# Output gates computed inside the recurrence's chunks, and the output stage as one pipeline of 64 heads

## The edit

In the first 12 of the 16 chunks, block 0 makes four heads' gates of one piece (chunks 0 to 3 piece 3, then piece 2, then piece 1). TensorE runs eight float32 products of 512 columns in place of the three of `keep_awake`; ScalarE applies the sigmoid out of PSUM; SyncE stores each head's gates to DRAM, and loads the gate weights in two halves per chunk, the second into a buffer that is free only after the chunk's first products. The state reads of block 1 wait for the stores that leave from their buffers. Chunks 12 to 14 keep the three products. The output stage becomes one unrolled loop over 64 heads, with two buffers each for outputs, gates and base; the gates are loaded. The token columns are now the stationary operand of the projection and Wo the moving one, in four products of 256 columns; the result comes out tokens by features, and neither the copy nor the transposes are needed. VectorE's three operations per head become two.

```diff
+    gate_d = dram("gate_d", (NCH - 1, 128, H * CH))
...
+        XG = take(2 * CH).rearrange("p (k n) -> p k n", k=2)
+        WGA = take(2 * 2 * DH).rearrange("p (c n) -> p c n", c=2)
         assert pos[0] <= XNT_AT, (pos[0], XNT_AT)
+        WGB = G2[:, 0:2 * 2 * DH].rearrange("p (c n) -> p c n", c=2)
+        GST = [STR[:, 0].rearrange("k g v -> k (g v)"), STR[:, 1].rearrange("k g v -> k (g v)"), G0[:, 1], G0[:, 0]]
...
-        GATE = take(H * CH).rearrange("p (h n) -> p h n", h=H)
+        GATEf = [take(H * CH)]
         WO = take(H * D).rearrange("p (h d) -> p h d", h=H)
-        OCf = take(CH * H)
-        OC = OCf.rearrange("v (l h b t) -> v h b l t", h=H, b=B, t=BL)
-        BASEC = take(4 * D).rearrange("p (q d) -> p q d", q=4)
+        OCf = [take(CH * H)]
+        BASEC = take(2 * 4 * D).rearrange("p (s q d) -> p s q d", s=2, q=4)
         SQO = take(2 * CH).rearrange("p (s n) -> p s n", s=2)
         RSTD = take(2 * CH).rearrange("p (s n) -> p s n", s=2)
         NRM = take(2 * CH).rearrange("p (s n) -> p s n", s=2)
-        AFF = take(2 * CH).rearrange("p (s n) -> p s n", s=2)
         Z = take(2 * CH).rearrange("p (s n) -> p s n", s=2)
-        YT = take(2 * CH).rearrange("p (c n) -> p c n", c=2)
         centre = take(128)
+        OCf.append(take(CH * H))
+        GATEf.append(take(H * CH))
         assert pos[0] <= XNT_AT
+        OC = [x.rearrange("v (l h b t) -> v h b l t", h=H, b=B, t=BL) for x in OCf]
+        GATE = [x.rearrange("p (h n) -> p h n", h=H) for x in GATEf]
...
+            wg_v = wgT.rearrange("(c p) n -> p c n", p=128)
+            xn_v = xnT_d.rearrange("p (k b n) -> p k b n", k=2, b=B)
+
+            def load_xg(col):
+                sp.dma_start(XG.rearrange("p k (b n) -> p k b n", b=B), xn_v[:, :, :, bass.ds(col, 128)]).then_inc(xg_in, 16)
+
+            def load_wga(q):
+                sp.dma_start(WGA, wg_v[:, :, DH * 4 * q:DH * (4 * q + 2)]).then_inc(wga_in, 16)
+
+            load_xg(128 * (NCH - 1) + HALO)
+            load_wga(0)
+
+            def load_outputs(c):
+                sp.dma_start(OCf[c % 2].rearrange("v (s x) -> v s x", s=4), o_d[4 * c:4 * c + 4].rearrange("s v l x -> v s (l x)")).then_inc(oc_in[c % 2], 16)
+
+            def chunk(n, i, c, nxt, nxt2, early):
+                if early:
+                    it, q = early
+                    sp.wait_ge(corr_full, n * 9 + 2)
+                    sp.dma_start(WGB, wg_v[:, :, DH * (4 * q + 2):DH * (4 * q + 4)]).then_inc(wgb_in, 16)
+                    for k in range(4):
+                        sp.wait_ge(early_gate, n * 4 + k + 1)
+                        lo = CH * (4 * q + k)
+                        sp.dma_start(gate_d[bass.ds(it, 1), :, lo:lo + CH].rearrange("c v x -> (c v) x"), GST[k]).then_inc(early_stored[k], 16)
+                        if k == 1:
+                            load_wga((q + 1) % 4)
+                    if q == 3:
+                        load_xg(it * -128 + (128 * (NCH - 2) + HALO))
...
+            sp.wait_ge(xg_in, 16 * (NCH - 1) + 16)
+            sp.wait_ge(wga_in, 16 * (NS - 4) + 16)
+
+            def load_base(c):
+                sp.dma_start(BASEC[:, c % 2], base_d.rearrange("(b c t) d -> c t b d", b=B, c=NCH)[c]).then_inc(base_in[c % 2], 16)
+
+            def load_gates(c):
+
+                sp.dma_start(GATEf[c % 2], gate_d[NCH - 1 - c]).then_inc(gate_in[c % 2], 16)
+
+            load_outputs(1)
+            load_gates(1)
+            load_base(0)
+            load_base(1)
+            for c in range(NCH):
+                if c + 2 < NCH:
+                    sp.wait_ge(cen_psum, c * H + H)
+                    load_outputs(c + 2)
+                    sp.wait_ge(gated, c * H + H)
+                    load_gates(c + 2)
                 for q in range(4):
-                    sp.wait_ge(fin, c * 4 + q + 2)
-                    sp.dma_start(out[bass.ds(c * 128 + T * q, 128), :], BASEC[:, q, :]).then_inc(out_stored, 16)
-                sp.wait_ge(out_stored, c * 64 + 64)
-                sp.dma_start(BASEC[:, :, :], base_d.rearrange("(b c t) d -> c t b d", b=B, c=NCH)[bass.ds(c + 1, 1)].rearrange("c t b d -> (c t) b d")).then_inc(base_in, 16)
-            for q in range(4):
-                sp.wait_ge(fin, (NCH - 1) * 4 + q + 2)
-                sp.dma_start(out[(NCH - 1) * 128 + T * q:NCH * 128 + T * q, :], BASEC[:, q, :]).then_inc(out_stored, 16)
+                    sp.wait_ge(fin, c * 4 + q + 1)
+                    sp.dma_start(out[c * 128 + T * q:c * 128 + T * q + 128, :], BASEC[:, c % 2, q, :]).then_inc(out_stored, 16)
+                if c + 2 < NCH:
+                    sp.wait_ge(out_stored, c * 64 + 64)
+                    load_base(c + 2)
...
                 def state_copy(s):
                     act.wait_ge(tr_psum, n * 16 + s + 1)
+                    if early and s < 2:
+                        act.wait_ge(early_stored[s], n * 16 + 16)
                     nc.scalar.copy(STR[:, s % 2].rearrange("k g v -> k (g v)"), bank(6)).then_inc(tr_ready, 1)
...
+                    if m == 0 and early:
+                        for k in range(4):
+                            act.wait_ge(early_psum, n * 4 + k + 1)
+                            if k == 2:
+                                act.wait_ge(r_stored, n * 128 + 64)
+                            nc.scalar.activation(GST[k], bank(6 + k % 2), ACT.Sigmoid).then_inc(early_gate, 1)
...
-            def project_out(c, more):
-                for h in range(H + 4 if more else H + 1):
...
+            for g in range(NCH * H + 1):
+                if g < NCH * H:
+                    act.wait_ge(cen_psum, g + 1)
+                    nc.scalar.activation(SQO[:, g % 2, :], bank(g % 3), ACT.Square).then_inc(squared, 1)
+                j = g - 1
+                if j >= 0:
+                    act.wait_ge(var_psum, j + 1)
+                    if j >= 2:
+                        act.wait_ge(normed, j - 1)
+                    nc.scalar.activation(RSTD[:, j % 2, :], bank(4 + j % 2), ACT.Abs_reciprocal_sqrt, bias=eps[:, 1:2], scale=1.0 / DH).then_inc(rstd, 1)
...
-            with dve.Fori(0, NCH) as c:
-                for h in range(H + 2):
...
+
+            def add_base(c):
+
+                dve.wait_ge(base_in[c % 2], 16 * (c // 2) + 16)
+                dve.wait_ge(y_step, c * H + H)
                 for q in range(4):
-                    dve.wait_ge(yt_psum, c * 4 + 2 * (q // 2) + 2)
-                    tt(BASEC[:, q, :], bank(4 + q // 2)[:, D * (q % 2):D * (q % 2 + 1)], BASEC[:, q, :], ALU.add).then_inc(fin, 1)
+                    acc = BASEC[:, c % 2, q, :]
+                    tt(acc, bank(6 + q // 2)[:, D * (q % 2):D * (q % 2 + 1)], acc, ALU.add).then_inc(fin, 1)
+
+            for g in range(NCH * H + 1):
+                if g >= H + 2 and g % H == 2:
+                    add_base(g // H - 1)
+                if g < NCH * H:
+                    dve.wait_ge(rstd, g + 1)
+                    if g >= 2:
+                        dve.wait_ge(gated, g - 1)
+                    nc.vector.scalar_tensor_tensor(NRM[:, g % 2, :], bank(g % 3), LNG, RSTD[:, g % 2, :], ALU.mult, ALU.mult).then_inc(normed, 1)
+                j = g - 1
+                if j >= 0:
+                    c, h = divmod(j, H)
+                    dve.wait_ge(normed, j + 1)
+                    if c == 0 and h % 4 == 0:
+                        dve.wait_ge(gate_ready, h // 4 + 1)
+                    elif c > 0 and h == 0:
+                        dve.wait_ge(gate_in[c % 2], 16 * ((c - 1) // 2) + 16)
+                    if j >= 2:
+                        dve.wait_ge(y_step, j - 1)
+                    nc.vector.scalar_tensor_tensor(Z[:, j % 2, :], NRM[:, j % 2, :], LNB, GATE[c % 2][:, h, :], ALU.add, ALU.mult).then_inc(gated, 1)
+            add_base(NCH - 1)
...
+                def early_gates():
+
+                    for k in range(4):
+                        if k == 0:
+                            pe.wait_ge(xg_in, early[0] * 16 + 16)
+                            pe.wait_ge(wga_in, n * 16 + 16)
+                        else:
+                            if k == 2:
+                                pe.wait_ge(wgb_in, n * 16 + 16)
+                            if k >= 2:
+                                pe.wait_ge(early_gate, n * 4 + k - 1)
+                        w = (WGA, WGB)[k // 2]
+                        for kt in range(2):
+                            ins = mm(bank(6 + k % 2), w[:, kt, DH * (k % 2):DH * (k % 2 + 1)], XG[:, kt, :], start=(kt == 0), stop=(kt == 1))
+                        ins.then_inc(early_psum, 1)
...
-                    if m == 0 and nxt:
+                    if m == 0 and early:
+                        early_gates()
+                    elif m == 0 and nxt:
                         keep_awake(3)
...
-            def project_out(c, more):
-                for h in range(H + 4):
...
             pe.wait_ge(centre_ready, 1)
             pe.wait_ge(ld_wo, 16)
-            with pe.Fori(0, NCH - 1) as c:
```

(99 more changed lines are left out.)

20 lines of the change are left out of this document (removed).

## The computation

```python
xn = _layernorm(x)
...
o = _recurrence(q, k, v, a, beta)
mu = o.mean(-1, keepdims=True)
var = ((o - mu) ** 2).mean(-1, keepdims=True)
o = (o - mu) * lax.rsqrt(var + 1e-05) * ln_g + ln_b
g = jax.nn.sigmoid(xn @ Wg.T).reshape(B_, T_, H, DV)
o = (o * g).reshape(B_, T_, H * DV)
return o @ Wo.T
...
x = x + attention(xn) + ffn(xn)
```

## The kernel as it stood

| what | value |
|---|---|
| median of 3 runs | 2566.15 us (2565.31 to 2570.42) |
| span of the profiled execution | 2570.0 us |
| busy in the span: TensorE, VectorE, ScalarE, GpSimd | 85%, 75%, 50%, 23% |
| output stage, first centring product to the end | 2229.9 to 2570.0 us |
| VectorE L1226, one operation of 128x512 | 0.69 us |
| VectorE L1232 and L1241, one operation of 128x512 | 0.54 and 0.69 us |
| ScalarE L879 and L885, one activation of 128x512 | 0.60 and 0.69 us |

### Its profile

How to read it: one execution, slowest core, us unless ns; L and a number is a source line. 1 busy time by engine, 2 the same in 40 slices (tenths; PEclk the granted TensorE clock), 3 DMA queues, 4 the chain that set the end, 5 groups by cost and what they waited for, 6 DMA issues and landing times.

```text
span 2570.0 us, 60812 instructions
## 1 busy us (share of the span) xinstructions
PE 2189.9 (85%) x21482; PEld 1615.4 (63%) x21482; DVE 1919.8 (75%) x4383; ACT 1284.1 (50%) x2748; POOL 578.0 (22%) x577
## 2 busy tenths in 40 slices
PE   7999999999957878878887887887788786799998
PEld 4445888888846667657666666766666664344343
DVE  4222999999968889888888988988888898633324
ACT  3000778777735445445445445544544544335443
POOL 0000354444432222222222222222222222200000
PEclk9999999999968888898889889888988988899999
DMA  6000477766696455555555556555555556310210
GB/s 247 9 8 14 162 265 267 269 252 248 240 333 203 158 185 187 170 192 186 166 193 181 187 173 196 183 172 194 180 187 172 181 186 218 145 66 17 82 69 21
DMA packets 211155, 434.45 MB, mean 169 GB/s; under 512 B 47152, under 2 KB 160552, under 8 KB 181720
## 3 DMA queue, kind: packets, MB, share of 16 engines
q1 hardware_dynamic: 207880, 420.24, 47.2%
q10 hardware_dynamic: 2976, 10.72, 1.1%
q0 software_dynamic: 48, 0.16, 0.0%
HBM read 295.13 MB, written 136.98 MB: 168 GB/s over the span
## 4 chain that ended last, share of the span: by engine, by line
PE 50%; DVE 23%; issue 13%; ACT 12%; DMA 1%; DVEq 1%; ACTq 1%; POOL 0%; POOLq 0%; SPq 0%
PE PS L1432 11%; DVE arena L1013 9%; ACT arena L800 5%; PE PS L1573 4%; PE PS L1378 4%; PE PS L1305 3%; PE PS L1420 3%; PE PS L1407 3%; PE PS L1471 3%; DVE arena L1047 3%; PE PS L1459 3%; DVE arena L1104 2%; PE PS L1328 2%; ACT arena L805 2%; PE PS L1559 2%
## 5 line engine op out<-in xcount | busy, mean ns | idle before, releaser
L1328 PE MATMUL PS<-arena 128*128 x2048 | 463.6, 386 | 1.8 <-DVEq L998 0.9
L1013 DVE SCALAR_TENSOR_TENSOR arena<-PS,SM,arena 128x256 f32<-128x256 f32 x1152 | 452.8, 479 | 15.5 <-ACT arena L670 15.5
L1328 PEld LDWEIGHTS PS<-arena 128*128 128x128 f32 x2048 | 383.4, 188 | 82.1 <-DVE arena L1013 6.5
L1432 PE MATMUL PS<-arena 128*128 128x128 f32 x1920 | 336.3, 329 | 77.1 <-ACT arena L805 76.2
L1432 PEld LDWEIGHTS PS<-arena 128*128 128x128 f32 x1920 | 285.0, 228 | 119.7 <-ACT arena L805 99.3
L578 POOL TENSOR_TENSOR arena<-arena 128x256 f32<-128x256 f32 x128 | 114.6, 896 | 1068.8 <-DVE arena L1119 1068.8
L800 ACT ACTIVATE arena<-arena 128x128 f32<-128x128 f32 x960 | 302.0, 395 | 0.0
L670 ACT ACTIVATE arena<-PS,SM 128x256 f32<-128x256 f32 x384 | 209.5, 564 | 89.3 <-PE PS L1328 84.3
L814 ACT COPY arena<-PS 128x256 f32<-128x256 f32 x240 | 89.5, 373 | 272.0 <-PE PS L1432 271.2
L826 ACT COPY arena<-PS 128x512 f32<-128x512 f32 (+1 forms) x188 | 91.0, 521 | 244.9 <-PE PS L1459 244.6
L1420 PE MATMUL PS<-ident,arena 128*128 128x128 f32 x960 | 180.0, 319 | 23.3 <-ACT arena L800 21.6
(11 more groups left out here) (134 smaller groups left out, 3598.2 us busy)
## 6 DMA issues: line engine op xcount, KB each, us to landing
arena<-g_d SPq DMA_DIRECT2D x126, 1024.0 KB, 5.1
arena<-vas_d SPq DMA_DIRECT2D x124, 384.0 KB, 3.2
vas_d<-arena SPq DMA_DIRECT2D x32, 1024.0 KB, 11.4
kq_d<-arena SPq DMA_DIRECT2D x8, 4096.0 KB, 11.5
arena<-kq_d SPq DMA_DIRECT2D x14, 2048.0 KB, 8.0
arena<-beta_d SPq DMA_DIRECT2D x8, 2048.0 KB, 9.2
kb_d<-arena SPq DMA_DIRECT2D x8, 2048.0 KB, 10.3
vas_d<-arena SPq DMA_DIRECT2D x8, 2048.0 KB, 12.4
```

Of the source, the lines that this page charges most:

```text
L1013: nc.vector.scalar_tensor_tensor(acc, raw[:, :, i:i + PT_], CW[:, w, i, hh:hh + 1], acc, ALU.mult, ALU.add).then_inc(job_free if i == TAPS ...
L1328: ins = mm(dst.rearrange("p (b n) -> p b n", b=B), W4[:, w, kt, DH * h:DH * (h + 1)], XNT[:, kt, :, bass.ds(c * PT_ + (HALO - halo), halo ...
L1432: ins = mm(bank(7)[:, 128 * gi:128 * (gi + 1)].rearrange("v (l x) -> v l x", l=NB), STR[:, s % 2, gi, :], KQ[d][:, :, p0:p0 + 2].rearrange ...
```

## On the chip

Run time went down by 2.4%.

The changed kernel takes 2507.97 us, the median of 4 runs (2504.3 to 2510.36), against 2566.26 us for the kernel before; the ratio is 0.9758, with a 95% interval of 0.9743 to 0.9773. That is 58 us less. In the profiled executions the span fell from 2570.0 to 2508.6 us, 61.4 us.

What follows compares the result with a forecast made beforehand. The prediction took TensorE to set the pace of the output stage: 2566 us, less 109 there, plus 58 for gates in twelve chunks, gives 2515 us, between 2490 and 2541.

Steps and rivals of the forecast that it cites:

- large term: Output stage: taking the gate products out of the loop brings it from 340 to 231 us, 109 us less.
- second term: Twelve chunks: the gates made there cost 4.6 to 5 us each, 58 us in all.
- nothing restarts between pieces: Output stage: 64 heads run on at 3.43 us each, with about 6 us of filling and 5 us of tail once.
- The token-stationary projection: Output stage: the projection still streams 1,024 columns per head, so 3.43 us a head remain.
- the sixteen passes end 4 us later than the six had: Block 0 of twelve chunks: five passes at the low clock, eleven at 0.43 us, ending near 1518.9.
- the last sigmoid: Twelve chunks: ScalarE's last sigmoid before the copy adds some 0.5 us.
- The chunk that was read: Twelve chunks: priced from one where VectorE's values were ready at 1513.45 and TensorE was already 1.4 us late.
- I see nothing that absorbs this.: Twelve chunks: transposes, copy and corrections follow in order, so the full 4.6 to 5 us delay counts in each.
- The gate stores and SyncE's waits I expect mostly hidden.: Twelve chunks: storing gates and SyncE's waits were expected to add little; no size was given.
- strongest way to slower: Twelve chunks: low clock through all 16 passes plus 2 us for weight load or SyncE queue, 2577 us; slower 0.05.

## Review

### Why the prediction was right, and which of its steps were not

The prediction was 2515 us, faster by 51; 2508 us was measured, faster by 58. Its large term, 109 us off the output stage, was right in size and cause (109.8 measured). Its second term, 58 us for the gates in the chunks, came out near the measured 48 partly by luck, as the reasoning behind it failed in three places.

**The main cause: the gate products left a stage that TensorE bounds.** The prediction read a head of the output stage as 5.15 us of TensorE's passes with nothing else in the chain of waits, took off the 1.72 us of gate products, and made 231 us of the 340. The stage took 230.3 us. With the gate products put back as products that nobody reads, and all else as changed, it took 311.4 us and the kernel 2593.6, more than before the change. So 81 of the 110 us are the gate products. The other 29 lie mostly at the three ends of pieces. The prediction had them in its sum (through the 340 us) and gave no reason but that nothing restarts between pieces, which is the smaller part: with the pieces run one after the other again the stage was only 3.7 us longer. By the trace of the kernel before, 9.1 us at each end went to a table load, the sigmoids, the copies and the transposes back, and all of these are gone; no run put them back alone. VectorE's two operations in place of three are not on the steady chain of waits, before or after.

**The token-stationary projection.** It was taken to stream as many columns and so to cost as much time. It took 1.73 us a head, before 1.72. Right: twice as many weight loads stayed hidden, at 0.19 us each beside passes of 0.215.

**The price in the chunks: 58 us predicted; 48 measured in the two traces, 45.8 of it in the twelve chunks; little of it comes from where the prediction put it.** The prediction let the sixteen passes end 4 us later than the six had, added 0.5 us for the last sigmoid, and took the sum twelve times.

- *The chunk that was read was not the common one.* The prediction took its times from the ninth chunk, where the keep-awake products ended 1.4 us after VectorE's values were ready, and so saw no slack. That chunk is the first of a group of four, and its first state update starts about 2 us later than elsewhere (7.0 us into the chunk, against 5.0). Only the fifth and the ninth chunk had no slack; in the first TensorE waited 1.4 us for VectorE, and in the other nine 2.1. In the three chunks that begin a group the change did cost what was predicted or more, 5.1, 5.5 and 6.9 us; in the other nine it cost 3.1 us on average. This is the seventh chunk before the change:

```profile
1322.65 4.54 PE L1500 MATMUL PS<-arena,ident 128*128 128x512 f32 x6
...
1329.25 0.43 PE L1459 MATMUL PS<-ident,arena 128*128 128x128 f32 x2 [2.06 <-DVE arena L1159]
```

  The keep-awake products ended at 1327.2 and the transposes waited another 2.06 us for VectorE.
- *"I see nothing that absorbs this."* With sixteen passes that nobody reads in place of six, and no gates, the kernel took 2468.4 us; with six such passes and no gates 2458.9 us. That is 9.6 us for twelve chunks, not 58, and nearly all of it in the three that begin a group. The first copy behind the passes was 2.0 us late in the common chunk, and the chunk was hardly longer (92.2 us against 92.1). The granted clock of the chunk rose from 0.87 to 0.91: of its two levels, 2.4 and 1.2 GHz, it spent about 17 us at the lower one and not 24. The sixteen products of the corrections right behind the copy took 0.67 us and not 1.14, and a group of eight products some 8 us later 1.16 and not 1.99: the longer unbroken work of block 0 repaid most of what it delayed.
- *"The gate stores and SyncE's waits I expect mostly hidden."* The stores are: with the second weight half loaded ahead of the keys, seven chunks with all stores and sigmoids took 92.0 to 92.6 us. The load of the second weight half was not hidden. It was issued behind 1 MB of keys, and TensorE waited for it in the middle of the gates, 7.5 us over the whole kernel. Issued ahead of the keys in nine of the twelve chunks, it landed sooner (a median of 3.4 us after its issue and not 5.3) and made the kernel 17.7 us faster (2490.3 us), more than twice all these waits together. The Trainium skill, "DMA: Bandwidth & Descriptors", section "Queues, rings and completion order", says that each DMA engine takes its descriptors in ring order. The two times to landing fit that, but the earlier load was also issued nearly 2 us earlier, and no run separates the two.

**What made short waits dear is the clock.** Sixteen passes in one piece, nobody reading them and no gates made: 2468.4 us. The same with a hole of 0.90 us after the eighth pass, and still no gate transfers in the chunks: 2521.9 us (its runs spread from 2500 to 2532), about 50 us for 11 us of holes. VectorE's work was the same and ScalarE's grew by 10.8 us in all, mostly the two short copies that make the hole; TensorE needed 45.4 us more for the same instructions, and its time at the low clock in the twelve chunks went from 223 to 340 us. Chunks with the identical hole took 99.1 us at a clock of 0.83 or 92.8 at 0.91. The Trainium skill, "TensorE: Matmul & The Clock Gate", section "HAM oscillation — how this bites in real kernels", describes a loop in which a wait for data between groups of products lets the clock fall in every turn. The runs here agree in part: the holes are much shorter than the waits in its example, and the low time grew in ten of the twelve chunks but not in the eighth and the twelfth (17.1 us in each, with and without the hole).

So of the 49 us between the changed kernel and the one without gates (2508.0 and 2458.9), 10 are the passes themselves, and 18 went when the weight load was issued ahead of the keys in nine chunks. That breaks in the gates cost several times their length is shown there and by the bare hole. The remaining 22 us lie mostly in the three chunks that begin a group: with the weight load moved ahead in the other nine alone, these three took 304.3 us, against 288.6 with sixteen bare passes. How the 22 us divide between the weight load, the sigmoids with their table load once in four chunks (1.28 us) and the clock was not measured apart. Nor is it explained why the last four chunks take about 2 us more in the kernels that store gates (366.1 us, and 365.6 with the earlier weight load, against 363.8 before and 363.2 without gates).

The prediction's strongest way to slower was ten microseconds a chunk, from a clock that stays low through all sixteen passes and a weight load that is 2 us late. The load was late, by up to 1.9 us. The clock did rise during the passes, near where the prediction had it rise: in the ninth chunk the first eight passes took 5.57 us, which at 0.85 and 0.43 us a pass is about five slow ones, an estimate. What the clock cost came later in the chunk, and all together it was four microseconds a chunk.

### What to carry to other kernels

In a stage whose chain of waits is one engine from end to end, work moved out of it pays by its full length, and the chain tells the length in advance (82 us expected, 81 measured). Where it is moved to, ask first whether it runs there in one piece, and order the loads that feed it ahead of bigger ones that are needed later. Before pricing an insertion from one turn of a loop, read the same lines in several turns: here the first of each four had less slack than the others, twice none. And count the ends of pieces by what stands in them, not by filling and draining: running the pieces apart again cost 3.7 us, where by the trace the sigmoids, copies and transposes at the three ends had taken 27.

### What the runs showed of the hardware that was not expected

- A hole of 0.90 us in TensorE's work, once in 92 us, cost 0.6 us in two chunks and up to 7.5 us in others. More work in the same place (ten more passes of 512 columns) cost 0.1 us in a common chunk. Over the kernels with sixteen passes, the chunks grew by about half of the added time at the low clock (55.7 us for 117, 38.3 for 70, 22.7 for 47).
- The chunks with sixteen passes, those that begin a group left aside, settle into a few lengths (92.0 to 92.8, about 95, 96 to 99 us) that go with the granted clock (0.91, 0.86 to 0.89, 0.83 to 0.88) and not the work of VectorE, which was busy for 78.2 to 79.6 us in every one. Why a chunk falls into one length or another was not worked out.
